# A recommendation tower on one core: the first late table prepared ahead of the first products, a fourth late table, and early ids spread once for two engines

## The chip, the cores and the metric

The kernel runs on one core of a Trainium2 chip. The metric is the device time of one execution in microseconds, the median of several runs. An execution's own time is longer than the span of its profile, since something lies around the span.

## The reference

For each of 512 samples, 26 embedding rows of 128 numbers are taken from 26 tables by the sample's ids. With the dense row x they make 27 fields; all 351 products of two different fields go, with x, into a small network:

```python
e = jnp.stack([tbl_0[ids[:, 0]], ..., tbl_25[ids[:, 25]]], axis=1)
combined = jnp.concatenate([dense[:, None, :], e], axis=1)
interactions = jnp.einsum('bfd,bgd->bfg', combined, combined)
z = jnp.concatenate([dense, interactions[:, iu, ju]], axis=1)   # upper triangle
h = jnp.concatenate([z, dense], axis=1)
h = jnp.maximum(h @ W_top1 + b_top1, 0.0)     # 607 x 512
h = jnp.maximum(h @ W_top2 + b_top2, 0.0)     # 512 x 256
y = h @ W_top3                                # 256 x 1
```

The tables have 1,000, 1,250, 12,500 or 125,000 rows.

## The kernel before, in words

The batch is worked in four tiles (t) of 128 samples. Each sample's fields are wanted as columns of the buffer `CT` (128 numbers down, samples and fields across). There are two ways into it.

**Gathered fields.** POOL (GpSimd) issues one indirect DMA for each field and tile (L309), 128 rows of 512 bytes. They come in six groups a tile (`GROUPS`). TensorE transposes a group into one of two banks (`transposes`, L357), and DVE or ACT, by `BY_ACT`, copies it into `CT` (`group`, L584 and L746).

**Looked-up fields.** Seven small tables (`ONEHOT`, 1,000 rows each) are loaded whole by SP (`load_table`, L245), on 125 partitions with 8 rows each, into four buffers `tab` (`TABS`): table i + 4 waits until the low part of table i is made. Field i is looked up for all 512 samples at once:

- `spread_ids` (L367): TensorE spreads the 512 ids of the table over 125 partitions of a PSUM bank. It does so twice, into bank `pI` for DVE and bank `pJ` for ACT.
- DVE compares the ids with the row numbers for six of the eight row blocks, in two instructions (L822). ACT makes the other two (`one_hot`, L593) from |row - id| (two Abs, L600) and one Relu (L605).
- ACT rounds the table to fp32r (`high_part`, L659), and DVE makes the rest (`low_part`, L799, four instructions, L805).
- TensorE multiplies: 8 matmuls of high, 8 of low (`look_up`, L378), and ACT copies the result into `CT` (`rows_found`, L588).

The order is written out by hand on each engine. On TensorE: transposes of a group (`FIRST_GROUPS`), look-up i, spread i + 2. On ACT: high i, one-hot i, rows found i - 1, group. On DVE: one-hot i, low i, group.

**Late tables.** The fields of `LATE` are gathered for tiles 0 and 1 (`EARLY`) and looked up for the 256 samples of tiles 2 and 3 (`spread_late_ids` L399, `late_one_hot` L829, `look_up_late` L410: 10 row blocks, so 20 matmuls, `late_rows_found` L666). Tables of this kind have numbers 7 to 9 in the list of looked-up tables (`NOH` is 7). Table 7 is looked up in tile 1's time, 8 and 9 in tile 2's. Their ids and results stand in halves of PSUM banks, `LATE_IDS` and `LATE_FOUND`, that the products also use, so that waits on `merged` stand ahead.

**Products and network, for each tile.** `products` (L500) makes four sets of 32 samples (`product_set`, L426, 128 matmuls in all, L437). For each set ACT copies a part into `MG` (`base_columns`, L608) and DVE merges the other (`merge`, L750, L753). When all four are merged, 16 moves carry them into `Z`, shared by DVE and ACT (`move`, `ACT_MOVES` is ACT's number of them for each tile). Then `layer1` (L510: L443 dense part with `w1s`, the sum of the two halves of `w1x`, made by DVE at L858; L450 the products' part with weights `w1z`), `hidden1` (ACT L643, DVE L783), `layer2` (L461), `hidden2`, `layer3`. In tile 1's time TensorE runs: products 0, transposes (1, 0) and (1, 1), late look-up 0, transposes (1, 2), half of layer 1 of tile 0, transposes (1, 3), the other half, transposes (1, 4) and (1, 5), a fill of idle matmuls (`fill`, L455), products 1. Here transposes (1, 2) wait for group (1, 0) to be copied out, and the products of a tile wait for its groups 4 and 5.

**SP's queue.** One queue carries ids, tables 0 to 3, then for tables 4 to 6 a table and a third of the 60 small pieces of `w1z` (`load_pairs`, L254), table 7, both halves of `w1x` (L275, L276), tables 8 and 9, `w2`, two biases and `w3` (L281 to L283).

Of the kernel before, what the change touches and what calls it, by code (L numbers as in the profile page):

```python
# [20 lines left out]
NOH = len(ONEHOT)  # L21

LATE = [12, 21, 22]
# [3 lines left out]
ROWS = {1: 1000, 12: 1250, 13: 1000, 18: 1000, 20: 1000, 21: 1250, 22: 1250, 23: 1000, 24: 1000, 26: 1000}  # L27
# [11 lines left out]
LATE_IDS = ((4, 0), (0, 0), (0, 1))  # L39
LATE_FOUND = ((5, 0), (1, 0), (2, 0))  # L40
# [24 lines left out]
ACT_MOVES = (12, 8, 8)  # L65
# [30 lines left out]
def dlrm_tower(nc, dense, ids, ids_by_table, tables, w1, b1, w2, b2, w3, out):  # L96
# [3 lines left out]
    with ctx:  # L100
# [60 lines left out]
        pJ = [pS[:, 2 + i, :] for i in range(2)]  # L161
# [41 lines left out]
        spread_act = sem("spread_act")  # L203
# [39 lines left out]
        @block.sync  # L243
        def _(sp):
            def load_table(i):  # L245
                if i >= TABS:
                    sp.wait_ge(low_ready, i - TABS + 1)
                n = KT[i] * DIM
                for part in (slice(0, 120), slice(120, PT)):
                    sp.dma_start(tab[part, i % TABS, 0:n],  # L250
                                 tables[LOOKED[i] - 1].rearrange("(p k) d -> p (k d)", k=KT[i])[part, :]
                                 ).then_inc(tab_in[i], 16)

            def load_pairs(pieces):  # L254
                for b, f, parts, n, row in pieces:
                    p0, k = PAD * (b // KZ) + f, b % KZ
                    src = w1[row:row + parts * n, :]
                    if n == 1:
                        sp.dma_start(w1z[p0:p0 + parts, k, :], src).then_inc(wz_in, 16)  # L259
                    else:  # L260
                        sp.dma_start(w1z[p0:p0 + 1, k:k + n, :], src.rearrange("(o n) h -> o n h", o=1)).then_inc(wz_in, 16)  # L261

            sp.dma_start(ids_sb[:, :, :], ids.rearrange("(t p) f -> p t f", p=P)).then_inc(ids_in, 16)
            sp.dma_start(idt[:, :], ids_by_table[:, :]).then_inc(idt_in, 16)
            load_table(0)
            sp.dma_start(dense_sb[:, :, :], dense.rearrange("(t p) d -> p t d", p=P)).then_inc(dense_in, 16)
            for i in range(1, TABS):
                load_table(i)
            sp.wait_ge(w1z_zero, 1)
            each = -(-len(pieces) // (NOH - TABS))  # L270
            for i in range(TABS, NOH):
                load_table(i)
                load_pairs(pieces[(i - TABS) * each:(i - TABS + 1) * each])
            load_table(NOH)
            sp.dma_start(w1x[:, 0, :], w1[0:DIM, :]).then_inc(wx_in, 16)  # L275
            sp.dma_start(w1x[:, 1, :], w1[DIM + PAIRS:2 * DIM + PAIRS, :]).then_inc(wx_in, 16)  # L276
            load_table(NOH + 1)
            load_table(NOH + 2)
            sp.dma_start(w2_sb[:, :, :], w2.rearrange("(m p) n -> p m n", p=P)).then_inc(w2_in, 16)
            with nc.allow_non_contiguous_dma(reason="a few hundred bias and weight words"):  # L280
                sp.dma_start(b1_sb[:, :], b1.rearrange("(m p) -> p m", p=P)).then_inc(small_in, 16)  # L281
                sp.dma_start(b2_sb[:, :], b2.rearrange("(m p) -> p m", p=P)).then_inc(small_in, 16)
                sp.dma_start(w3_sb[:, :], w3.rearrange("(m p) o -> p (m o)", p=P)).then_inc(small_in, 16)  # L283
            sp.wait_ge(y_ready, TILES)
            sp.dma_start(out.rearrange("b o -> o b"), y[:, :]).then_inc(out_done, 16)
            sp.wait_ge(out_done, 16)
# [61 lines left out]
        def _(pe):  # L348
# [18 lines left out]
            def spread_ids(i):  # L367
# [3 lines left out]
                if i >= 2:  # L371
                    pe.wait_ge(onehot_ready, 2 * (i - 1))
                nc.tensor.matmul(pI[i % 2][0:PT, :], column, idr[:, :], start=True, stop=True).then_inc(spread, 1)  # L373
                if i >= 2:
                    pe.wait_ge(away_ready, i - 1)
                nc.tensor.matmul(pJ[i % 2][0:PT, :], column, idr[:, :], start=True, stop=True).then_inc(spread_act, 1)  # L376
# [22 lines left out]
            def spread_late_ids(j):  # L399
                if j == 0:  # L400

                    pe.wait_ge(onehot_ready, 2 * NOH)
                else:

                    pe.wait_ge(merged, 2 * SETS)
# [4 lines left out]
            def look_up_late(j):  # L410
                i = NOH + j
                n = KT[i]
                pe.wait_ge(high_ready, i + 1)
# [12 lines left out]
            def product_set(t, r):  # L426
# [3 lines left out]
                if n == GRAM_BANKS - 1:  # L430

                    pe.wait_ge(found_ready, NOH + 1)
                for q in range(PER_SET):
# [88 lines left out]
            transposes(1, 1)  # L522
            look_up_late(0)
# [10 lines left out]
            fill(3, SETS)  # L534
# [6 lines left out]
            spread_late_ids(1)  # L541
            spread_late_ids(2)
            layer1(1)
            transposes(2, 1)
            look_up_late(1)
            transposes(2, 2)
            transposes(2, 3)
            look_up_late(2)
# [31 lines left out]
        def _(act):  # L580
# [12 lines left out]
            def one_hot(i):  # L593
                act.wait_ge(spread_act, i + 1)
# [3 lines left out]
                for a in range(KA):  # L598
                    k = n - KA + a
                    last = nc.scalar.activation(away[:, a, :], pJ[i % 2][0:PT, :], ACT.Abs, bias=rows_of(i)[:, k:k + 1], scale=-1.0)  # L600
                last.then_inc(away_ready, 1)
                act.wait_ge(away_ready, i + 1)
# [67 lines left out]
            for i in range(NOH):  # L670
                if i == 0:
                    one_hot(i)
                high_part(i)
                if i == 0:
                    act.wait_ge(xT_ps, 1)
                    copy(xT[:, :], pT[1][:, :, :].rearrange("p t b -> p (t b)")).then_inc(xT_ready, 1)
                else:
                    one_hot(i)
                if i == 1:
                    act.wait_ge(xT_ready, 1)  # L680
                    copy(all_columns(0), by_quadrant(xT[:, :])).then_inc(x_field, 1)
                if i >= 1:
                    rows_found(i - 1)
                for g in FIRST_GROUPS.get(i, ()):
                    if BY_ACT[g]:
                        group(0, g)
            act.wait_ge(found_ps, NOH)
# [3 lines left out]
            high_part(NOH)  # L691
# [10 lines left out]
            groups(1, (0, 1))  # L702
            late_rows_found(0)
            high_part(NOH + 1)
            groups(1, (2, 3))
            high_part(NOH + 2)
            groups(1, (4, 5))
            hidden1(0)
# [4 lines left out]
            move(1, 1, 2)  # L713
            groups(2, (0, 1))
            hidden1(1)
            late_rows_found(1)
            groups(2, (2, 3))
            late_rows_found(2)
# [19 lines left out]
        def _(dve):  # L738
# [77 lines left out]
            for i in range(NOH):  # L816
                dve.wait_ge(spread, i + 1)
                if i >= 2:
# [10 lines left out]
            def late_one_hot(j):  # L829
                i = NOH + j  # L830

                dve.wait_ge(spread_late, NL if j else 1)
# [19 lines left out]

            late_one_hot(0)
            for r in range(SETS):
                merge(0, r)
            low_part(NOH)
            dve.wait_ge(wx_in, 32)
            nc.vector.tensor_tensor(w1s[:, :], w1x[:, 0, :], w1x[:, 1, :], ALU.add).then_inc(w1s_ready, 1)  # L858
            groups(1, (0, 1))
            move(0)  # L860
            groups(1, (2, 3))
            hidden1(0)
            low_part(NOH + 1)
# [9 lines left out]
            late_one_hot(1)  # L873
            late_one_hot(2)
            hidden1(1)
            groups(2, (2, 3))
# [48 lines left out]
```

## Time and profile before

| what | value |
|---|---|
| runs, us | 113.13, 114.37, 113.06 (median 113.13) |
| the profiled execution, us | 114.2 |
| its span, us | 112.4 |
| mean granted TensorE clock | 1.00 |
| TensorE matmul busy | 101.3 us, 90% |
| weight load busy | 86.4 us, 77% |
| DVE busy | 78.7 us, 70% |
| ACT busy | 69.0 us, 61% |
| POOL busy | 71.0 us, 63% |
| DMA | 12.40 MB, mean 110 GB/s |

Busy time is a share of the span. The profiled execution is one run of its own; its own time lies 1.8 us over its span.

### The profile page before, as it was taken

Reading aid. Unit: us, or ns where it says so; the run is one execution under the profiler, and the core shown is the slowest. Engines: PE = TensorE matmul, PEld = TensorE weight load, DVE = VectorE, ACT = ScalarE, POOL = GpSimd, SP = SyncE. Lnnn points to the kernel's source line nnn. Section 1 sums busy time; section 2 is a strip of 40 time slices with the busy share of each in tenths; the row PEclk is TensorE's granted clock in tenths of the full one; section 3 lists DMA queues with packets and bytes.
Section 4 is the critical chain, followed back from the end, with each engine's and each line's share of the span. In section 5 each row is a group of like instructions: output and inputs, shape, how many; then the busy total and the mean of one; then the engine's idle time right before and its main releaser. Section 6 shows DMA issues by size and latency. Waiting matters only on the chain.

```text
span 112.4 us, 2688 instructions
## 1 busy us (share of the span) xinstructions
PE 101.3 (90%) x1045; PEld 86.4 (77%) x1045; DVE 78.7 (70%) x149; ACT 69.0 (61%) x126; POOL 71.0 (63%) x82
## 2 busy tenths in 40 slices
PE   3968999999999999974998998999699898899993
PEld 3726866868677887954998987999699796798991
DVE  4798999899999975559778489985348524079211
ACT  7498988969998953079994372066338605257021
POOL 4577677777777787777777677767776774000000
DMA  3999999987648999994221212121221221000000
GB/s 48 228 242 232 214 198 188 183 194 181 171 71 220 227 195 227 201 253 91 80 63 47 51 48 70 47 53 47 69 54 47 47 69 48 6 0 6 0 0 1
DMA packets 7275, 12.40 MB, mean 110 GB/s; under 512 B 3292, under 2 KB 4316, under 8 KB 7251
## 3 DMA queue, kind: packets, MB, share of 16 engines
q1 hardware_dynamic: 5023, 7.65, 31.3%
q0 software_dynamic: 2240, 4.59, 17.3%
q8 instruction: 8, 0.13, 0.5%
q14 instruction: 4, 0.03, 0.1%
HBM read 12.23 MB, written 0.00 MB: 109 GB/s over the span
## 4 chain that ended last, share of the span: by engine, by line
PE 40%; SPq 17%; DMA 16%; DVE 11%; ACT 8%; issue 6%; POOL 1%; POOLq 0%; DVEq 0%; ACTq 0%
DMA tab<-in_tbl_dram 13%; PE pS L450 12%; PE pS L437 9%; SPq L259 8%; SPq L261 7%; PE pS L417 5%; DVE Z L744 4%; PE pT L364 3%; PE pS L443 3%; DVE MG L753 3%; DVE low L805 3%; DMA rows<-in_tbl_dram,ids_sb 2%; PE pT L482 2%; SPq L250 2%; ACT high L582 2%
## 5 line engine op out<-in xcount | busy, mean ns | idle before, releaser
L309 POOL DMA_INDIRECT rows<-in_tbl_dram,ids_sb x70 | 69.6, 994 | 22.3 <-issue 19.8
L822 DVE TENSOR_TENSOR onehot<-row_f,pS 125x1536 fp32r<-125x1536 f32 x14 | 23.8, 1741 | 0.6 <-PE pS L373 0.6
L437 PE MATMUL pS<-CT 128*64 128x54 f32 x512 | 15.8, 222 | 1.6 <-ACT CT L582 1.6
L437 PEld LDWEIGHTS pS<-CT 128*64 128x64 f32 x512 | 15.3, 138 | 2.3 <-ACT CT L582 1.5
L386 PE MATMUL pS<-onehot,high 125*128 125x512 f32 x56 | 16.4, 439 | 0.6 <-ACT high L582 0.6
L582 ACT COPY CT<-pT 128x512 f32<-128x512 f32 (+2 forms) x12 | 10.9, 906 | 8.6 <-PE pT L364 8.6
L805 DVE TENSOR_TENSOR low<-tab,high 125x256 fp32r<-125x256 f32 (+1 forms) x40 | 15.0, 433 | 0.4 <-ACT high L582 0.4
L450 PE MATMUL pS<-Z,w1z 128*128 128x128 f32 x112 | 15.0, 277 | 0.2 <-ACT Z L582 0.2
L386 PE MATMUL pS<-onehot,low 125*128 125x512 f32 x56 | 14.2, 395 | 0.0
L753 DVE COPY_PREDICATED MG<-mask,pS 128x208 f32<-128x208 int32 x16 | 5.9, 390 | 11.6 <-ACT MG L582 11.6
L450 PEld LDWEIGHTS pS<-Z,w1z 128*128 128x128 f32 x112 | 13.6, 192 | 0.5 <-DVE Z L740 0.3
L386 PEld LDWEIGHTS pS<-onehot,high 125*128 125x128 f32 x56 | 11.0, 208 | 3.6 <-ACT high L582 1.0
L582 ACT CAST high<-tab 125x1024 fp32r<-125x1024 f32 (+1 forms) x10 | 11.2, 1119 | 4.0 <-DMA tab<-in_tbl_dram 4.0
L740 DVE COPY CT<-pT 128x384 f32<-128x384 f32 (+3 forms) x12 | 9.3, 772 | 6.1 <-PE pT L364 6.1
L582 ACT COPY CT<-pS 128x512 f32<-128x512 f32 (+3 forms) x11 | 9.4, 876 | 5.9 <-PE pS L386 4.1
L386 PEld LDWEIGHTS pS<-onehot,low 125*128 125x128 f32 x56 | 10.7, 190 | 2.6
L364 PE MATMUL pT<-ident,rows 128*128 128x128 f32 x70 | 11.1, 279 | 0.8 <-DMA rows<-in_tbl_dram,ids_sb 0.8
L582 ACT COPY Z<-MG 27x128 f32<-27x128 f32 (+1 forms) x37 | 10.2, 276 | 2.6 <-DVE MG L753 2.1
L582 ACT COPY MG<-pS 128x224 f32<-128x224 f32 x16 | 5.2, 349 | 8.7 <-PE pS L437 8.0
L364 PEld LDWEIGHTS pT<-ident,rows 128*128 128x128 f32 x70 | 7.9, 141 | 3.2 <-issue 1.7
L837 DVE TENSOR_TENSOR onehot<-row_f,pS 125x1280 fp32r<-125x1280 f32 x6 | 8.6, 1481 | 2.2 <-PE pS L407 2.2
L600 ACT ACTIVATE away<-pS,row_f 125x512 f32<-125x512 f32 x14 | 8.8, 683 | 1.4 <-PE pS L376 1.4
(57 smaller groups left out, 110.5 us busy)
## 6 DMA issues: line engine op xcount, KB each, us to landing
tab<-in_tbl_dram SPq DMA_DIRECT2D x7, 480.0 KB
tab<-in_tbl_dram SPq DMA_DIRECT2D x3, 600.0 KB
rows<-in_tbl_dram,ids_sb POOLq DMA_INDIRECT x70, 3.7
w1x<-in_W_top_dram SPq DMA_DIRECT2D x2, 256.0 KB, 11.4
w_sb<-in_W_top_dram SPq DMA_DIRECT2D x1, 512.0 KB, 19.6
w1z<-in_W_top_dram SPq DMA_DIRECT2D x14, 26.0 KB
dense_sb<-in_r_dense_output_dram SPq DMA_DIRECT2D x1, 256.0 KB, 4.6
w1z<-in_W_top_dram SPq DMA_DIRECT2D x16, 4.0 KB
```

The lines of the kernel that those rows point to most:

```text
L259: sp.dma_start(w1z[p0:p0 + parts, k, :], src).then_inc(wz_in, 16)
L309: pool.indirect_dma_start(out=rows[t % 2][:, PLACE[f], :], out_offset=None, in_=tables[f - 1][:, :], in_offset=bass.IndirectOffsetOnAxis(a ...
L364: last = nc.tensor.transpose(pT[i % 2][:, n, :], rows[t % 2][:, PLACE[f], :], ident[:, :])
L386: last = nc.tensor.matmul(pF[i % 2], part[:, i % 2, k * DIM:(k + 1) * DIM], onehot[:, i % 2, k, :], start=(part is high and k == 0), stop= ...
L437: last = nc.tensor.matmul(gram_bank(t, r)[HALF * h:HALF * (h + 1), :, :, q], both.rearrange("p c f -> p (c f)"), both[:, :, 0:FIELDS], sta ...
L450: last = nc.tensor.matmul(layer1_block(t, m), w1z[:, k, m * P:(m + 1) * P], Z[t % 2][:, :, k, :], start=False, stop=(k == KZ - 1))
L582: return nc.scalar.copy(dst, src)
L600: last = nc.scalar.activation(away[:, a, :], pJ[i % 2][0:PT, :], ACT.Abs, bias=rows_of(i)[:, k:k + 1], scale=-1.0)
L740: return nc.vector.tensor_copy(dst, src)
L753: nc.vector.copy_predicated(merged_columns(t, r, SHIFT), keep, gram_bank(t, r)[:, :, 0:SHIFT, :]).then_inc(merged, 1)
L805: last = nc.vector.tensor_tensor(low[:, i % 2, cols], tab[:, i % TABS, cols], high[:, i % 2, cols].bitcast(fp32), ALU.subtract)
L822: nc.vector.tensor_tensor(onehot[:, i % 2, ks, :], rows_of(i)[:, ks, None].to_broadcast(shape), pI[i % 2][0:PT, None, :].to_broadcast(shap ...
```

## The change

- `LATE` gets a fourth table, field 17 (1,250 rows), which so is looked up and no longer gathered for tiles 2 and 3. The late tables are now numbers 7 to 10. Late look-up 1 moves from tile 2's time into tile 1's, in place of the fill; 2 and 3 are in tile 2's.
- Table 7 is issued by SP ahead of the last third of the weight pieces. ACT makes its high part before the last early rows are copied, DVE its low part before the late one-hot. Tables 9 and 10 are issued behind `w2`, the biases and `w3`.
- An early table's ids are spread once, into `pI`. ACT's Abs (`away_from`) reads the bank first, and DVE's one-hot waits for it. ACT's order becomes: away i + 1, rows found i - 1, high i + 1, Relu i + 1, group.
- DVE makes 6 of tile 0's moves (4 before), ACT 10 (12 before), and DVE's moves come ahead of group (1, 0).

```diff
-LATE = [12, 21, 22]
+LATE = [12, 21, 22, 17]
-LATE_IDS = ((4, 0), (0, 0), (0, 1))
-LATE_FOUND = ((5, 0), (1, 0), (2, 0))
+LATE_IDS = ((4, 0), (1, 0), (0, 0), (0, 1))
+LATE_FOUND = ((5, 0), (0, 0), (1, 0), (2, 0))
-ACT_MOVES = (12, 8, 8)
+ACT_MOVES = (10, 8, 8)
...
             for i in range(TABS, NOH):
                 load_table(i)
+                if i == NOH - 1:
+                    load_table(NOH)
                 load_pairs(pieces[(i - TABS) * each:(i - TABS + 1) * each])
-            load_table(NOH)
...
             load_table(NOH + 1)
-            load_table(NOH + 2)
...
+            load_table(NOH + 2)
+            load_table(NOH + 3)
...
                 if i >= 2:
+                    pe.wait_ge(away_ready, i - 1)
                     pe.wait_ge(onehot_ready, 2 * (i - 1))
                 nc.tensor.matmul(pI[i % 2][0:PT, :], column, idr[:, :], start=True, stop=True).then_inc(spread, 1)
-                if i >= 2:
-                    pe.wait_ge(away_ready, i - 1)
-                nc.tensor.matmul(pJ[i % 2][0:PT, :], column, idr[:, :], start=True, stop=True).then_inc(spread_act, 1)
...
+                elif j == 1:
+                    pe.wait_ge(merged, 1)
...
+                if j == 1:
+                    pe.wait_ge(merged, SETS)
...
+                if n == 2 * GRAM_BANKS - 1:
+                    pe.wait_ge(late_ready, 2)
...
             transposes(1, 1)
+            spread_late_ids(1)
             look_up_late(0)
...
-            fill(3, SETS)
+            look_up_late(1)
             products(1)
...
-            spread_late_ids(1)
             spread_late_ids(2)
+            spread_late_ids(3)
             layer1(1)
             transposes(2, 1)
-            look_up_late(1)
+            look_up_late(2)
             transposes(2, 2)
             transposes(2, 3)
-            look_up_late(2)
+            look_up_late(3)
...
+            def away_from(i):
+                act.wait_ge(spread, i + 1)
...
+                    last = nc.scalar.activation(away[:, a, :], pI[i % 2][0:PT, :], ACT.Abs, ...)
                 last.then_inc(away_ready, 1)
...
+            for i in range(1, NOH):
+                if i + 1 < NOH:
+                    away_from(i + 1)
+                rows_found(i - 1)
+                if i + 1 < NOH:
+                    high_part(i + 1)
+                    one_hot(i + 1)
...
+            high_part(NOH)
             act.wait_ge(found_ps, NOH)
...
-            high_part(NOH)
...
             groups(1, (0, 1))
+            high_part(NOH + 1)
             late_rows_found(0)
-            high_part(NOH + 1)
             groups(1, (2, 3))
             high_part(NOH + 2)
+            hidden1(0)
             groups(1, (4, 5))
-            hidden1(0)
+            late_rows_found(1)
...
             move(1, 1, 2)
+            high_part(NOH + 3)
             groups(2, (0, 1))
...
             for i in range(NOH):
                 dve.wait_ge(spread, i + 1)
+                dve.wait_ge(away_ready, i + 1)
...
+            low_part(NOH)
             late_one_hot(0)
             for r in range(SETS):
                 merge(0, r)
-            low_part(NOH)
             dve.wait_ge(wx_in, 32)
             nc.vector.tensor_tensor(w1s[:, :], w1x[:, 0, :], w1x[:, 1, :], ALU.add).then_inc(w1s_ready, 1)
+            move(0)
             groups(1, (0, 1))
-            move(0)
+            late_one_hot(1)
             groups(1, (2, 3))
+            low_part(NOH + 1)
             hidden1(0)
-            low_part(NOH + 1)
             groups(1, (4, 5))
...
-            late_one_hot(1)
             late_one_hot(2)
+            late_one_hot(3)
             hidden1(1)
+            low_part(NOH + 3)
```

## Rows read from the trace of the kernel before

**Rows 1.** The page, groups by line: busy, mean ns | idle before.
```profile
L309 POOL DMA_INDIRECT rows<-in_tbl_dram,ids_sb x70 | 69.6, 994 | 22.3 <-issue 19.8
```

**Rows 2.** The chain that ended last: start us, us, what.
```profile
32.66 14.93 DMA tab<-in_tbl_dram
...
60.70 3.96 PE pS L437 x128
...
76.80 2.37 PE pS L417 x20
...
93.30 2.51 DMA rows<-in_tbl_dram,ids_sb
```

**Rows 3.** Timeline 0 to 45 us, first look-ups: start, us, instruction, idle before.
```profile
5.18 3.42 DVE L822 TENSOR_TENSOR onehot<-row_f,pS 125x1536 fp32r<-125x1536 f32 x2 [0.63 <-PE pS L373]
...
5.60 1.27 ACT L600 ACTIVATE away<-pS,row_f 125x512 f32<-125x512 f32 x2 [1.43 <-PE pS L376]
...
8.94 3.70 PE L386 MATMUL pS<-onehot,high 125*128 125x512 f32 x8 [0.64 <-ACT high L582]
...
8.99 1.43 DVE L805 TENSOR_TENSOR low<-tab,high 125x256 fp32r<-125x256 f32 x4 [0.39 <-ACT high L582]
...
12.10 1.97 PEld L386 LDWEIGHTS pS<-onehot,low 125*128 125x128 f32 x8
...
14.43 0.49 PE L373 MATMUL pS<-idr,pick 26*125 26x512 f32 x1
...
15.01 3.41 DVE L822 TENSOR_TENSOR onehot<-row_f,pS 125x1536 fp32r<-125x1536 f32 x2
```

**Rows 4.** The same timeline, end of the first stage; last two from 43 on.
```profile
20.25 0.87 DVE L740 COPY CT<-pT 128x384 f32<-128x384 f32 x1 [0.48 <-PE pT L364]
...
39.22 1.41 DVE L805 TENSOR_TENSOR low<-tab,high 125x256 fp32r<-125x256 f32 x4
...
40.77 1.82 PEld L386 LDWEIGHTS pS<-onehot,low 125*128 125x128 f32 x8
...
43.49 3.94 PE L437 MATMUL pS<-CT 128*64 128x54 f32 x128 [0.16 <-ACT CT L582]
43.54 2.88 DVE L837 TENSOR_TENSOR onehot<-row_f,pS 125x1280 fp32r<-125x1280 f32 x2 [2.16 <-PE pS L407]
```

**Rows 5.** Timeline 43 to 80 us, tile 1.
```profile
50.47 3.52 ACT L582 COPY Z<-MG 27x128 f32<-27x128 f32 x12 [0.61 <-DVE MG L753]
...
51.89 0.72 DVE L858 TENSOR_TENSOR w1x<-w1x 128x512 f32<-128x512 f32 x1
...
52.53 0.82 DVE L740 COPY CT<-pT 128x384 f32<-128x384 f32 x1
...
53.51 0.63 PE L364 MATMUL pT<-ident,rows 128*128 128x128 f32 x4
...
57.03 0.61 DVE L783 TENSOR_SCALAR h<-pS,b_sb 128x128 f32<-128x128 f32 x2 [1.52 <-DMA w_sb<-in_W_top_dram]
...
59.13 0.60 PE L364 MATMUL pT<-ident,rows 128*128 128x128 f32 x4
```

**Rows 6.** w1x's issue; both halves' landings; a window (last: PEclk, DMA share, GB/s).
```profile
33.45 0.43 SPq L276 DMA_DIRECT2D w1x<-in_W_top_dram  x1
...
DMA to landing us min/median/max: 6.4/6.4/6.4
...
DMA to landing us min/median/max: 16.4/16.4/16.4
...
31.00:33.00 2.00, 2.00 (x10) 1.62 (x9) 2.00 (x3) 1.97 (x4) 1.39 (x3) 1.00 0.19 57
```

**Rows 7.** Timeline 80 to 113 us, last transposes of tile 3.
```profile
92.58 0.49 PE L364 MATMUL pT<-ident,rows 128*128 128x128 f32 x3
...
95.86 0.33 PE L364 MATMUL pT<-ident,rows 128*128 128x128 f32 x1 [0.47 <-DMA rows<-in_tbl_dram,ids_sb]
```

More of the change, by code:

```diff
@@ L26 @@
 PT = 125
-ROWS = {1: 1000, 12: 1250, 13: 1000, 18: 1000, 20: 1000, 21: 1250, 22: 1250, 23: 1000, 24: 1000, 26: 1000}
+ROWS = {1: 1000, 12: 1250, 13: 1000, 17: 1250, 18: 1000, 20: 1000, 21: 1250, 22: 1250, 23: 1000, 24: 1000, 26: 1000}
 KT = [ROWS[f] // PT for f in LOOKED]
@@ L160, in dlrm_tower @@
         pI = [pS[:, 4 + i, :] for i in range(2)]
-        pJ = [pS[:, 2 + i, :] for i in range(2)]
         pF = [pS[:, i, :] for i in range(2)]
@@ L202, in dlrm_tower @@
         spread = sem("spread")
-        spread_act = sem("spread_act")
         spread_late = sem("spread_late")
@@ L591, in rows_found @@
                 copy(all_columns(f), by_quadrant(pF[i % 2])).then_inc(found_ready, 1)
-            def one_hot(i):
-                act.wait_ge(spread_act, i + 1)
+            def away_from(i):
+                act.wait_ge(spread, i + 1)
                 n = KT[i]
@@ L599, in one_hot @@
                     k = n - KA + a
-                    last = nc.scalar.activation(away[:, a, :], pJ[i % 2][0:PT, :], ACT.Abs, bias=rows_of(i)[:, k:k + 1], scale=-1.0)
+                    last = nc.scalar.activation(away[:, a, :], pI[i % 2][0:PT, :], ACT.Abs, bias=rows_of(i)[:, k:k + 1], scale=-1.0)
                 last.then_inc(away_ready, 1)
+            def one_hot(i):
+                n = KT[i]
                 act.wait_ge(away_ready, i + 1)
@@ L668, in late_rows_found @@
                 copy(all_columns(LATE[j], EARLY), by_quadrant(late_found(j))).then_inc(late_ready, 1)
[L670 to L683, printed above, removed]
+            away_from(0)
+            high_part(0)
+            one_hot(0)
+            act.wait_ge(xT_ps, 1)
+            copy(xT[:, :], pT[1][:, :, :].rearrange("p t b -> p (t b)")).then_inc(xT_ready, 1)
+            away_from(1)
+            high_part(1)
+            one_hot(1)
+            act.wait_ge(xT_ready, 1)
+            copy(all_columns(0), by_quadrant(xT[:, :])).then_inc(x_field, 1)
+            for i in range(1, NOH):
[5 more added lines that the diff above has]
+                    one_hot(i + 1)
                 for g in FIRST_GROUPS.get(i, ()):
@@ L713, in _ @@
             move(1, 1, 2)
+            high_part(NOH + 3)
             groups(2, (0, 1))
             hidden1(1)
-            late_rows_found(1)
+            late_rows_found(2)
             groups(2, (2, 3))
-            late_rows_found(2)
+            late_rows_found(3)
             groups(2, (4, 5))
@@ L830, in late_one_hot @@
                 i = NOH + j
-                dve.wait_ge(spread_late, NL if j else 1)
+                dve.wait_ge(spread_late, NL if j >= 2 else j + 1)
                 dve.wait_ge(found_ps, i - 1)
```

## The prediction, before the result was known

> **What bounds the kernel now.** I read the page's shares first, then the chain of work that ended last, then the timeline along it. TensorE is busy for 90% of the span and POOL issues a gather almost without a break: 70 of 994 ns with 0.3 us between, 1.25 us a gather over most of the run [rows 1]. The chain [rows 2] shows where each of them sets the pace, and the timeline of the stage around each step of it shows what stood beside it. In the middle it stands on the DMA of the first late table (number 7 of the looked-up ones): its data come 14.93 us after the issue, at 47.6, and only then can ACT split it. At the end it stands on a gather: the one issued at 93.30 lets the last transpose start only at 95.86 [rows 7]. Between, from the products of tile 1 at 60.70 on, the chain is TensorE with the short merges and moves, and I take that part as rigid: what the products of tile 1 gain or lose, TensorE carries to tile 3. The first stage (seven early tables) is read on DVE: its one-hots and low parts run back to back from 8.99 to 40.6 but for one gap of 0.48 [rows 3, 4].
>
> **Part 1, the shared ids bank, first stage.** Seven second spreads go from TensorE and `away_from` and `one_hot` share one bank with DVE, in turn. Removed: 7 matmuls of about 0.3 us. Five lie in the steady loop, so TensorE gains about 1.5 us, but that is worth nothing there while DVE is the bound: the last low part ends at 39.22 + 1.41 = 40.63, and TensorE's low matmuls that need it start at 40.77, a slack of 0.14 [rows 4].
> Added: DVE waits for ACT's two Abs before each one-hot. For table 0 ACT can start when DVE did, at 5.18, needs 1.27, so DVE starts at about 6.5 and ends at 9.94; the low part started at 8.99 before, as high was late by 0.39, and high is now in time. Lag 0.95 [rows 3]. For table 2 the wait comes after the spread at 14.43: 14.43 + 0.49 + 0.06 + 1.25 + 0.05 = 16.28, where DVE started at 15.01. Lag 1.27. The gap of 0.48 before the first transposed group at 20.25 takes that much back, as its transposes are earlier now. Lag 0.78. From table 3 on away(i+1) comes some 1.8 us after the end of look-up i-1, and DVE reaches it 0.3 to 1 us later, so nothing is added. The lag goes into the end of the last look-up less the 0.14 of slack, with 0.1 for ACT's later copy of the fourth group (the transposes of group 6 wait for it): the first products start at 43.49 + 0.73 = 44.22. Bounds: 0 (if DVE's wait were wholly free) and 2.4. The upper end is the pace of TensorE: its first eight matmuls of a look-up took from 8.94 to 12.10, 0.40 us each, against 0.29 for the eight that follow, up to the spread at 14.43, gap included [rows 3]: near the lower of its two levels (1.2 GHz) and then the upper (2.4), though the mean granted clock is given as 1.00. If the new stall of 0.4 us inside the first look-up keeps the slow pace for 8 more, that is 8 x 0.2 = 1.6 more.
>
> **Part 2, the first late table ahead.** SP issues it behind table 6, before the third share of the weight pieces, at about 27 and not at 32.3 (the chain's step begins at 32.66, [rows 2]); ACT splits it at about 41.3, DVE makes its low part at 42.6 to 44.2, in time that both spent idle (DVE's next one-hot waited 2.16 for its ids till 43.54 [rows 4]). DVE then has the one-hot (2.88, [rows 4]) at 44.3 to 47.1 and the merges up to 48.9, the last behind the fourth set's copy; before, w1's sum came only at 51.89 [rows 5], behind low part and merges. The late look-up (2.37 us, [rows 2]) runs at 49.2 to 51.6 without a hole. All other things equal, DVE would go on from 48.96 with w1's sum, 0.64 (51.89 to 52.53), six moves of 0.293 (ACT's rate, 12 in 3.52) and the group, 0.7, to 52.1, and TensorE's third transposes start at 52.2 and not at 53.51: 1.3 earlier. ACT's ten moves end at 51.95, no limit.
> But w1's sum also waits for w1x. SP issued its second half at 33.45 and it landed 16.4 later, at 49.85 [rows 6]; DVE did not see it, being at work till 51.89. The change puts a table in front of it that was in front of it already, so nothing goes from the work ahead of it. Bounds for its landing: 40 (6.4 after the issue, which the first half took) and 50.8 (SP is 0.9 later with table 4, as the first low part is). I take 49.85, the row. Then: sum to 50.5, six moves to 52.3, group (1, 0) to 53.0, transposes (1, 2) at 53.1, 0.4 earlier than before, not 1.3. This wait also hides up to 0.9 us more lag of the first stage.
>
> **Part 3, the fourth late table.** Two gathers go, one of tile 2 and one of tile 3: 2 x 1.25 = 2.5 us off POOL's chain, which is the wait at the end: the last transpose could start at 93.36 [rows 7]. Also two transposes of 0.11. Added on TensorE: one spread (hidden behind the late look-up's inputs) and one late look-up of 2.37 in tile 1, in place of the fill of 3 (six records, 0.67); the hole of about 0.46 that stood between that fill and the products is covered. From transposes (1, 2) to (1, 4) the distance is 59.13 - 53.51 = 5.62 [rows 5]. New: 53.1 + 5.62 + 0.44 + 2.36 = 61.5 against 60.70, so 0.8 later. DVE's one-hot (2.9) and low part (1.7) for it lie ahead of 58.8 and are needed at 60.3. High and low of table 10 (1.3 and 1.7) fall behind move 1 on ACT and behind hidden1 on DVE, where both next wait for TensorE's transposes: I cost them at nothing, and at 1.7 if that cover were gone.
> Tables 9 and 10 now stand behind w2 and the small loads. DVE saw the small loads at 57.03 [rows 5], 7.2 after w1x, with two tables and w2 between; I share that out as 2.2 a table, so the small loads come at about 54.8 and table 9 at 57.0. ACT wants it at 57.2, ahead of group (1, 5) and hidden1, and these must be done by 61.5; a split is 1.3, hidden1 and the group 1.3 more. I cost it at nothing, and it would cost something only from 59.0 on.
>
> **The sum.** Products of tile 1: +0.8. Tile 2: one transpose less, -0.11. Tile 3 unhindered by gathers: transposes (3, 2) at 92.58 + 0.8 - 0.11 = 93.27; 0.34 for them, 0.33 for the three of group 3, fill 0.67, 0.11, fill 0.45: the last transpose at 95.15, after its data (93.4). Before 95.86: 0.7 us gained [rows 7]. The tail is untouched. Span 112.4 - 0.7 = 111.7. The profiled execution took 114.2, 1.8 outside the span, and gives 113.5; the median of the three runs, 113.13, is 1.07 below it, so I forecast 112.4.
>
> **Rivals.**
> A. w1x lands early (before 49.0). For it: the DMA engines stood at a share of 0.19 from 31 to 33 [rows 6], and the table now goes in ahead of that. Against: its 16.4 us to landing came after that lull, as with the table in front of it. Then products of tile 1 at 60.6, the last transpose at 94.25, gain 1.6: 111.5.
> B. The gathers stay the bound. TensorE's part is then shorter than I work out by at least another 0.9, for instance since the order of tile 1 leaves no wait at all. Gain 2.5: 110.6. Against: the added look-up is 2.37 of real work.
> C. Slower: the first stage. TensorE keeps the slow pace through the first look-ups; DVE and ACT read the ids in turn, so each one-hot is behind by it. Price 0.2 us a matmul. 0.9 of it is hidden by w1x's landing and 0.7 is the forecast gain: it decides from 1.6 us (8 slow matmuls) on; with 14 it is 2.8 and gives 114.3. For it: 16 slow matmuls would only be what the first eight did. Against: look-up 0 starts 0.6 earlier.
> D. Table 9 lands two shares late, at 60.5, and ACT stands in front of group (1, 5): 1.5 lost, and the gain of 0.7 with it: 113.9. Against: it is one table's share more than the queue's own pace gives.
> The measurement of this kernel can tell about 2%, 2.3 us, from no change.
>
> **How the numbers follow.** Forecast 0.45, its own range 111.9 to 113.0; A 0.25; B 0.12; C 0.1; D 0.08. Under 110.87 (over 2% faster) lies most of B: 0.11. Over 115.4 only a worse C: 0.03. Within 2%: 0.86. The range reaches to A and half of B below and to most of C and D above: 110.8 to 113.8.
>
> **What would show it.** Right: DVE's first one-hot at about 6.5, the third at 16.3; ACT's high of table 7 before 43; first products near 44.2; no stall in the first late look-up; DVE waits for the DMA of w1x at about 49 to 49.9; products of tile 1 at 61.5; no DMA wait at the last transposes; a last gather ending near 91.7. Wrong: products of tile 1 before 60.5 (A or B) or after 62.5 (C or D); the chain still on a gather at the end (B); the first one-hot at 5.2.

## The result, and the profile after

The change makes the kernel slower, by about 1%: the medians of 20 runs each are 115.0 us against 114.28, and the ratio is 1.0115, with a 95% interval of 1.0086 to 1.0145. The runs of one kernel spread widely (112.8 to 116.2 for the kernel before), so all ratios and median spans here are taken over the fast runs alone, those within 1.5% of the same kernel's fastest, which is why the ratio is not that of the two medians. A second measurement on another chip gave 1.0118 (1.0073 to 1.0162). The forecast was 112.4 us, with a range of 110.8 to 113.8. The profiled execution took 114.9 with a span of 112.7, where it was 114.2 and 112.4.

So the difference has two parts. The median span rises from 111.9 to 112.9 (second measurement), and what lies outside the span from 1.81 to 2.19 us. The profile can show the first part only, and of that this one execution shows 0.3.

The chain that ended last is another one: it stands on POOL's gathers from the start to 53.19, and then on one landing.

```profile
53.19 6.54 DMA rows<-in_tbl_dram,ids_sb
...
59.78 0.44 PE pT L364 x2
60.22 2.30 PE pS L421 x20
62.52 3.90 PE pS L444 x128
```

The gather issued at 53.19 is the last of tile 1. It lets TensorE transpose only at 59.78, 6.54 us on. In the kernel before the chain met its gather only at the end [rows 2].

The first stage in the timeline (start, us, instruction, idle before); it answers to [rows 3, 4]:

```profile
5.19 1.26 ACT L608 ACTIVATE away<-pS,row_f 125x512 f32<-125x512 f32 x2 [1.00 <-PE pS L374]
...
6.59 3.42 DVE L841 TENSOR_TENSOR onehot<-row_f,pS 125x1536 fp32r<-125x1536 f32 x2 [2.04 <-ACT away L608]
...
11.94 2.25 PEld L384 LDWEIGHTS pS<-onehot,low 125*128 125x128 f32 x8
...
16.45 3.42 DVE L841 TENSOR_TENSOR onehot<-row_f,pS 125x1536 fp32r<-125x1536 f32 x2 [0.42 <-issue]
...
40.08 1.43 DVE L822 TENSOR_TENSOR low<-tab,high 125x256 fp32r<-125x256 f32 x4
...
40.38 1.31 ACT L590 CAST high<-tab 125x1280 fp32r<-125x1280 f32 x1
...
41.56 1.70 PEld L384 LDWEIGHTS pS<-onehot,low 125*128 125x128 f32 x8 [0.34 <-DVE low L822]
...
44.16 1.03 PE L444 MATMUL pS<-CT 128*64 128x54 f32 x28 [0.16 <-ACT CT L590]
```

DVE starts behind ACT's Abs at 6.59, its third one-hot stands at 16.45, and its low part of table 6 at 40.08 holds TensorE back by 0.34. The first products come at 44.16, 0.67 later than before. Table 7 is split at 40.38, long ahead of its use.

Tile 1, which answers to [rows 5]:

```profile
48.82 0.68 DVE L877 TENSOR_TENSOR w1x<-w1x 128x512 f32<-128x512 f32 x1
...
49.26 1.45 PE L421 MATMUL pS<-onehot,high 125*128 125x256 f32 x10
...
51.14 0.83 DVE L757 COPY CT<-pT 128x384 f32<-128x384 f32 x1
...
52.12 0.63 PE L364 MATMUL pT<-ident,rows 128*128 128x128 f32 x4 [0.24 <-DVE CT L757]
...
55.88 0.66 PE L364 MATMUL pT<-ident,rows 128*128 128x128 f32 x4 [0.90 <-DMA rows<-in_tbl_dram,ids_sb]
...
58.61 0.38 PE L364 MATMUL pT<-ident,rows 128*128 128x128 f32 x2
...
59.78 0.44 PE L364 MATMUL pT<-ident,rows 128*128 128x128 f32 x2 [0.79 <-DMA rows<-in_tbl_dram,ids_sb]
...
62.45 3.94 PE L444 MATMUL pS<-CT 128*64 128x54 f32 x128
```

The sum of w1 (48.82), the unbroken late look-up (49.26) and transposes (1, 2) at 52.12, 1.39 sooner than before, are Part 2 at work. Then come two stalls that the kernel before did not have: 0.90 in front of transposes (1, 3) and 0.79 in front of (1, 5), both ended by a gather's landing. Products of tile 1 start at 62.45, 1.75 later than before.

What the DMA engines did then stands in the windows (the last three columns are granted clock, DMA share and GB/s; ahead of them stand the length and the busy time, with the instructions, of PE, PEld, DVE, ACT and POOL). Beside them stands how long the five gathers issued from 48.9 to 54.5 took from issue to landing. The changed kernel's windows:

```profile
48.00:52.00 4.00, 3.88 (x32) 3.34 (x28) 3.34 (x9) 3.21 (x12) 3.08 (x4) 1.00 0.76 188
52.00:56.00 4.00, 2.98 (x25) 2.82 (x26) 4.00 (x4) 2.75 (x3) 3.08 (x4) 1.00 0.98 216
56.00:60.00 4.00, 3.21 (x29) 2.97 (x29) 2.83 (x9) 2.87 (x4) 3.09 (x4) 1.00 0.30 82
```

The landings of these gathers in the changed kernel (tile `rows`, 49 to 55 us):

```profile
DMA to landing us min/median/max: 3.8/6.5/7.6
```

The windows of the kernel before:

```profile
48.00:52.00 4.00, 1.80 (x14) 1.35 (x12) 2.85 (x9) 3.33 (x11) 3.08 (x4) 1.00 0.84 210
52.00:56.00 4.00, 3.92 (x30) 3.57 (x31) 3.44 (x7) 3.88 (x10) 3.09 (x4) 1.00 0.26 68
56.00:60.00 4.00, 4.00 (x38) 4.00 (x37) 2.66 (x7) 3.28 (x4) 3.08 (x4) 1.00 0.23 62
```

And its landings:

```profile
DMA to landing us min/median/max: 3.1/3.6/5.3
```

From 52 to 56 the kernel before moved 68 GB/s, little but gathers; the changed kernel moves 216 at a share of 0.98. These are tables 9 and 10, which SP issues at 47.98, behind w2 and the small loads. SP's timeline in the changed kernel shows why so late:

```profile
36.74 3.08 SPq L279 DMA_DIRECT2D b_sb<-in_b_top_dram  x1
39.86 6.57 SPq L280 DMA_DIRECT2D b_sb<-in_b_top_dram  x1
46.47 1.47 SPq L281 DMA_DIRECT2D w_sb<-in_W_top_dram  x1
47.98 1.94 SPq L248 DMA_DIRECT2D tab<-in_tbl_dram  x4
```

Issuing the two small bias loads and `w3` held SP from 36.74 to 47.94, 11.2 us, and the tables stood behind them. So from 45 to 48 the DMA engines were at a share of 0.32 (0.96 in the kernel before), and the tables' bytes came later, on top of the last gathers of tile 1. The median landing of these gathers goes from 3.6 to 6.5 us. The kernel before had slow landings too (5.0 to 6.6 us for the gathers issued from 44 to 48, at a DMA share of 0.97), but its transposes came late enough not to wait for them. The Trainium skill (DMA: Bandwidth & Descriptors, Queues, rings and completion order) says that a DMA engine takes turns between the queues that have work for it; the landings agree: the gathers come from POOL's queue and the tables from SP's, and beside a busy SP queue a gather took 6.5 us where it took 3.6.

Tile 3, which answers to [rows 7]:

```profile
91.12 0.95 POOL L309 DMA_INDIRECT rows<-in_tbl_dram,ids_sb  x1 [0.30 <-issue]
...
94.16 0.82 PE L364 MATMUL pT<-ident,rows 128*128 128x128 f32 x6
...
95.66 0.30 PE L364 MATMUL pT<-ident,rows 128*128 128x128 f32 x1
...
96.24 0.27 PE L364 MATMUL pT<-ident,rows 128*128 128x128 f32 x1
...
97.18 3.94 PE L444 MATMUL pS<-CT 128*64 128x54 f32 x128 [0.22 <-ACT CT L590]
```

The last gather is issued 2.2 us sooner (93.30 before), and no transpose waits for one. But TensorE itself comes only now, and the products of tile 3 begin at 97.18 (96.86 before).

### The profile page after: what moved, and what is told of

Same layout as the page of the kernel before. It is cut to its first block, busy times and chain, and to the rows that moved or that the text cites. A ratio compares the mean times of both kernels' runs of the same rounds, so it can differ in the third digit from the quotient of the medians.

```text
span 112.7 us, 2719 instructions
## 1 busy us (share of the span) xinstructions
PE 101.7 (90%) x1051; PEld 86.3 (77%) x1051; DVE 83.4 (74%) x157; ACT 69.6 (62%) x126; POOL 69.3 (61%) x80
## 4 chain that ended last, share of the span: by engine, by line
POOL 34%; PE 33%; issue 13%; DMA 8%; DVE 8%; ACT 3%; DVEq 0%; POOLq 0%
POOL rows L309 34%; PE pS L444 9%; PE pS L457 8%; PE pS L421 6%; DMA rows<-in_tbl_dram,ids_sb 6%; DVE Z L761 4%; PE pT L364 2%; PE pS L450 2%; DMA ids_sb<-in_ids_dram 2%; DVE MG L770 2%; PE pS L476 2%; ACT Z L590 2%; PE pT L457 2%; PE pS L466 1%; ACT MG L590 1%
## 5 line engine op out<-in xcount | busy, mean ns | idle before, releaser
L309 POOL DMA_INDIRECT rows<-in_tbl_dram,ids_sb x68 | 67.9, 998 | 21.8 <-issue 20.4
L384 PE MATMUL pS<-onehot,high 125*128 125x512 f32 x56 | 17.1, 447 | 0.4 <-DVE onehot L841 0.4
L822 DVE TENSOR_TENSOR low<-tab,high 125x256 fp32r<-125x256 f32 (+1 forms) x44 | 16.7, 445 | 0.0
L590 ACT COPY CT<-pT 128x512 f32<-128x512 f32 (+3 forms) x12 | 10.3, 860 | 7.6 <-PE pT L364 7.4
L384 PE MATMUL pS<-onehot,low 125*128 125x512 f32 x56 | 14.7, 406 | 0.0
L770 DVE COPY_PREDICATED MG<-mask,pS 128x208 f32<-128x208 int32 x16 | 6.2, 392 | 11.2 <-ACT MG L590 11.0
L590 ACT COPY CT<-pS 128x512 f32<-128x512 f32 (+3 forms) x12 | 10.1, 857 | 6.0 <-PE pS L421 3.9
L590 ACT CAST high<-tab 125x1024 fp32r<-125x1024 f32 (+1 forms) x11 | 12.6, 1145 | 0.6 <-DMA tab<-in_tbl_dram 0.4
L856 DVE TENSOR_TENSOR onehot<-row_f,pS 125x1280 fp32r<-125x1280 f32 x8 | 11.5, 1484 | 0.1
L590 ACT COPY Z<-MG 27x128 f32<-27x128 f32 (+1 forms) x35 | 9.6, 275 | 2.4 <-DVE MG L770 2.0
```

The source lines that it names most:

```text
L309: pool.indirect_dma_start(out=rows[t % 2][:, PLACE[f], :], out_offset=None, in_=tables[f - 1][:, :], in_offset=bass.IndirectOffsetOnAxis(a ...
L384: last = nc.tensor.matmul(pF[i % 2], part[:, i % 2, k * DIM:(k + 1) * DIM], onehot[:, i % 2, k, :], start=(part is high and k == 0), stop= ...
L590: return nc.scalar.copy(dst, src)
L770: nc.vector.copy_predicated(merged_columns(t, r, SHIFT), keep, gram_bank(t, r)[:, :, 0:SHIFT, :]).then_inc(merged, 1)
L822: last = nc.vector.tensor_tensor(low[:, i % 2, cols], tab[:, i % TABS, cols], high[:, i % 2, cols].bitcast(fp32), ALU.subtract)
L856: nc.vector.tensor_tensor(late_onehot(i)[:, ks, :], rows_of(i)[:, ks, None].to_broadcast(shape), late_ids(j)[0:PT, None, :].to_broadcast(s ...
```

## The experiments

Three theories went into them. **G**: tables 9 and 10 share the DMA engines with tile 1's last gathers. **B**: the first stage's lag from the shared bank is carried to the end. **L**: the added late look-up costs its time in tile 1 whatever waits. **T** came up later, from profiles in which ACT waits for table 6. Ratios are to the kernel before, run beside each version on the same chip; different groups of versions ran on different chips. A profile shows one execution, and the executions of one kernel differ by more than most of the effects below, so the ratios decide and the profiles only show where the time went in that execution.

**A fifth of the bytes of tables 9 and 10.**

```diff
-                    sp.dma_start(tab[part, i % TABS, 0:n], ...[part, :]
+                    first = 1024 if i >= NOH + 2 else 0
+                    sp.dma_start(tab[part, i % TABS, first:n], ...[part, first:n]
```

> The changed kernel, with the loads of tables 9 and 10 cut to their last 256 of 1,280 columns (a fifth of the bytes); what the last two late look-ups find is then not the table's. Nothing else is moved. Theory G (the two tables share the DMA engines with tile 1's last gathers, which therefore land late): the stalls of TensorE at transposes (1, 3) and (1, 5), 0.90 and 0.79 in the changed kernel, go; products of tile 1 at 61.2 to 61.6 and not 62.45; about 1 us less than the changed kernel, so 1.000 to 1.005 against the kernel before. Theory L (the added late look-up itself costs the time in tile 1): stalls may go, but products of tile 1 stay at 62 or later, ratio 1.01.

Measured 0.9934 (0.9895 to 0.9972), a median span of 111.4: the direction is G's, and the gain is larger than G gave it (1.000 to 1.005). TensorE's products in the timeline:

```profile
45.54 3.94 PE L445 MATMUL pS<-CT 128*64 128x54 f32 x128 [0.15 <-ACT CT L591]
...
61.67 3.94 PE L445 MATMUL pS<-CT 128*64 128x54 f32 x128
```

Between first products and products of tile 1 lie 16.13 us, against 18.29 in the changed kernel, and no line between them names a gather. The bytes are what costs. The 61.67 is late because the first products are (45.54 and not 44.16): in this execution ACT waited 2.0 us for table 6.

**Table 9 ahead of w2 again.**

```diff
             load_table(NOH + 1)
+            load_table(NOH + 2)
             sp.dma_start(w2_sb...
...
-            load_table(NOH + 2)
             load_table(NOH + 3)
```

> The changed kernel, with table 9 issued where the kernel before had it, ahead of w2; table 10 stays behind the small loads. Theory G: half of the traffic leaves the 48 to 56 us stretch; the stalls at (1, 3) and (1, 5) shrink from 1.7 together to under 0.9; 0.5 to 1 us less than the changed kernel. If the gathers wait for whatever the queue holds, early or late, the stalls only move to earlier groups and the time stays (ratio 1.01).

0.9997 (0.9953 to 1.0042). As G has it; the time did not stay. In its profile one gather wait is left, 0.32 us at (1, 5), and 16.74 us lie between the two sets of products.

**Two banks.** The two matmuls, `spread_act` and `pJ` come back and `dve.wait_ge(away_ready, i + 1)` goes.

> The changed kernel, with the early ids spread twice again, into a bank for each engine, and DVE not waiting for ACT's Abs. The first products come at 43.5 and not 44.16. Theory G: tile 1 waits for its gathers all the same, so the products of tile 1 stay at 62.2 to 62.5 and the time is that of the changed kernel within 0.2 us. Theory B (the first stage's lag of 0.67 us is carried to the end): products of tile 1 at 61.8, 0.6 to 0.7 us less.

1.0008 (0.9965 to 1.0052), span 112.0. That gains more than G allowed, and by the number it is nearer to B. But the trace does not show B's way (TensorE's timeline):

```profile
43.51 3.94 PE L448 MATMUL pS<-CT 128*64 128x54 f32 x128 [0.16 <-ACT CT L594]
...
55.85 0.66 PE L366 MATMUL pT<-ident,rows 128*128 128x128 f32 x4 [1.53 <-DMA rows<-in_tbl_dram,ids_sb]
...
61.44 3.94 PE L448 MATMUL pS<-CT 128*64 128x54 f32 x128
```

The first products are at 43.51, yet (1, 3) still waits till 55.85, as before the edit (55.88). What went is the stall at (1, 5). SP issued tables 9 and 10 at 45.66 here, 2.3 us sooner than in the changed kernel's profile, so that they may have been out of the way of the last gather; but that gather was also issued 0.64 us sooner (53.19 in the changed kernel), as POOL's timeline has it, and this profile does not separate the two:

```profile
52.55 0.94 POOL L311 DMA_INDIRECT rows<-in_tbl_dram,ids_sb  x1 [0.31 <-issue]
```

**Late look-up 1 in tile 2.**

```diff
-            look_up_late(1)
+            fill(3, SETS)
             products(1)
...
             layer1(1)
+            look_up_late(1)
             transposes(2, 1)
```

> The changed kernel, with late look-up 1 run in tile 2's time (behind layer 1 of tile 1) and the fill of 3 back in its old place; its one-hot is still made in tile 1. Theory G: the stalls at (1, 3) and (1, 5) stay as they are, products of tile 1 start at about 60.8, and tile 2 gets the 2.35 us back, so the time is the changed kernel's or up to 0.6 more (the fill's 0.67 is added). Theory L: tile 2 has cover for it, and the time falls by 1 us or more.

The excerpt shows the order on TensorE only. The result of look-up 1 also moves to another PSUM bank, ACT copies it out later, and the waits on it move along. Measured 1.0205 (1.0148 to 1.0262), span 114.6. L had forecast a gain and got a loss. It is worse than G allowed as well, because another wait is in it: DVE's one-hot for late look-up 3 needs the buffer of look-up 1 and stood 3.5 us for it, and TensorE then stood 0.52 for DVE inside look-up 3. In the profile the products of tile 1 come at 60.64, with a gather's wait of 0.96 at (1, 3) still ahead of them, and those of tile 2 at 83.81, 23.2 us on, against 19.4 in the changed kernel. The look-up's own 2.35 is in these 3.8 more, so tile 2 shows no cover for it; the rest belongs to the edit and not to L.

**Two banks and table 9 together**, then **tables 5 and 6 sooner** (cuts of the weight pieces at 12, 26 and 38), alone and with both.

> The changed kernel with two banks for the early ids and table 9 ahead of w2, both edits of before together. If the lag of the first stage (theory B) and the gathers beside the late tables (theory G) are two terms that add up: 0.7 and 0.5 us of span less than the changed kernel, first products at 43.5, stalls at (1, 3) and (1, 5) under 0.5 together, ratio 0.988 to 0.995. If both edits only move the same wait: ratio 1.000, as each alone.

> The changed kernel, with the first weight pieces cut at 12, 26 and 38 and not at 20 and 40, so that tables 5 and 6 are issued some 3 and 4 us sooner, at 16.5 and 22, and table 7 at 26.6 behind 12 more pieces. Theory T (in many executions table 6 lands behind ACT's first free moment, 36.2, because SP issues it 0.9 later than before and table 7 stands right behind it): no wait of ACT for table 6, the executions lie closer together, and the span falls by 0.3 to 0.8. If table 6 matters in few executions only: no difference beyond 0.2.

> Two banks, table 9 ahead of w2, and tables 5 and 6 sooner. If the three terms B, G and T add up, this is the fastest: ratio 0.982 to 0.99; its gathers (68) end near 91.7 and then set the end of tile 3's transposes, so not below 0.978.

Measured 0.9966 (0.9915 to 1.0017), 1.0104 (1.0069 to 1.0140) and 0.9988 (0.9944 to 1.0032). The first adds up only weakly; its profile has no gather's wait ahead of the products of tile 1 (16.18 us between the two sets). T falls: with the tables sooner neither profile shows ACT waiting for table 6, and with that edit alone the span is still 112.8. The third misses its range of 0.982 to 0.99, and its profile has 1.52 us of a gather's wait at (1, 5) again, though table 9 is out of the way.

**The kernel before with one part of the change each.**

> The kernel before, with Part 1 of the change alone: ids spread once, DVE behind ACT's Abs, ACT's new order. First products 0.7 later, at 44.2. The kernel before waits in tile 1 for table 7 (landing at 47.6) and in tile 3 for gathers (1.4 us of slack), so a lag of 0.7 is covered: ratio 0.998 to 1.003. If the lag is carried even so (table 7, issued by the same queue 0.9 later, also lands later): 1.004 to 1.008.

> The kernel before, with two banks still, and ACT alone in the changed order (Abs of table i + 1 ahead of the rows found, high and Relu). DVE waits for nothing new. If what one bank cost the kernel before (1.0063) is DVE's later start, this is 1.000 within 0.003. If it is ACT's order (the fourth group copied later, the tables wanted sooner), it is 1.003 to 1.007 as well.

> The kernel before, with Part 2 alone: table 7 issued behind table 6, its high and low parts made ahead of the first products, 6 and 10 moves. TensorE's holes in the first late look-up (0.57 and 1.65) go, products of tile 1 at 59.5 to 60.4; but the last gathers of tile 3 stay where they are (issue at 93.3), so the end does not move: ratio 0.997 to 1.002. The time outside the span stays at 1.8.

> The kernel before, with Part 3 alone: field 17 looked up for tiles 2 and 3, late look-up 1 in tile 1 in place of the fill, table 10 behind the small loads, table 7 and the ids banks as before. TensorE carries 2.4 us more in tile 1 behind the hole of table 7: products of tile 1 at 62 to 62.5, the gathers no longer wait at the end: ratio 1.002 to 1.010. If the added part of the time outside the span (1.8 before, 2.2 in the changed kernel) comes from the fourth table, it is 2.1 or more here.

| kernel before with | ratio, interval | median span | outside |
|---|---|---|---|
| Part 1, one bank (e8) | 1.0063 (1.0021 to 1.0105) | 112.9 | 1.80 |
| ACT's order only (e10) | 1.0012 (0.9957 to 1.0066) | 111.7 | 1.82 |
| Part 2, table 7 ahead (e11) | 1.0002 (0.9966 to 1.0039) | 112.1 | 1.81 |
| Part 3, fourth table (e12) | 1.0035 (1.0000 to 1.0070) | 112.2 | 1.91 |

The kernel before itself had a median span of 111.75 beside each of them. Of the expectations, the second branch came for e8 (the lag is carried) and the first for e10. The ratios of e11 and e12 lie in their ranges, but e12's 1.91 outside the span is short of the 2.1 expected if the fourth table alone made the difference. TensorE's timeline of tile 3 with Part 1 alone:

```profile
94.32 0.66 PE L362 MATMUL pT<-ident,rows 128*128 128x128 f32 x4 [1.38 <-DMA rows<-in_tbl_dram,ids_sb]
...
96.72 0.33 PE L362 MATMUL pT<-ident,rows 128*128 128x128 f32 x1 [0.45 <-DMA rows<-in_tbl_dram,ids_sb]
...
97.72 3.94 PE L433 MATMUL pS<-CT 128*64 128x54 f32 x128 [0.22 <-ACT CT L578]
```

Products of tile 1 begin at 60.69 (60.70 before), so table 7 covered the lag, but the last gather was issued at 94.16 and not 93.30, and (3, 3) and (3, 5) wait for gathers. That this is Part 1's cost is not shown: of the 0.86, 0.27 stood already ahead of the first gather (3.91 and 3.64, both behind the ids), and e10, which costs nothing by its ratio, has its last gather later still in its profile, at 94.54. ACT's order is not likely the cause, by e10, though its interval reaches 1.0066. With Part 2 alone DVE meets w1x in its timeline:

```profile
49.80 0.69 DVE L859 TENSOR_TENSOR w1x<-w1x 128x512 f32<-128x512 f32 x1 [1.01 <-DMA w1x<-in_W_top_dram]
```

TensorE's transposes (1, 2) then start at 53.13, the 53.1 of the prediction's working with that wait.

**The late tables out of the way.** Table 9 ahead of w2, and table 10 behind tile 1's last transposes:

```diff
             load_table(NOH + 1)
+            load_table(NOH + 2)
             sp.dma_start(w2_sb...
...
-            load_table(NOH + 2)
+            sp.wait_ge(transposed, 2 * NG)
             load_table(NOH + 3)
```

With two banks (e9) and with the one bank of the change (e13):

> The changed kernel with two banks and table 9 ahead of w2, and SP waiting for tile 1's last transposes before it issues table 10. Theory G: no table is in flight while tile 1's gathers land, the stalls at (1, 3) and (1, 5) are gone, products of tile 1 at 60.6 or 17.0 after the first products, and the span falls by another 0.3 to 0.5 against the same without the gate: ratio 0.990 to 0.995, clearly under 1. If the remaining time is not the gathers', the ratio stays at 0.997.

> The changed kernel with table 9 ahead of w2 and table 10 gated behind tile 1's last transposes, but with its one bank. If the two terms are separate, one bank costs here what it cost between the changed kernel and the two-bank one (0.5 to 0.75 us of span): ratio 1.000 to 1.003. If it only cost something by shifting the tables onto the gathers, the gate removes that as well: ratio 0.994 to 0.997.

0.9947 (0.9905 to 0.9989) and 0.9969 (0.9934 to 1.0004). The second ran beside the changed kernel itself, which had 1.0118 and 112.9 of span there; its own median span is 111.3. TensorE's timeline in that kernel:

```profile
44.47 3.94 PE L445 MATMUL pS<-CT 128*64 128x54 f32 x128 [0.15 <-ACT CT L591]
...
52.45 0.63 PE L365 MATMUL pT<-ident,rows 128*128 128x128 f32 x4 [0.26 <-DVE CT L758]
...
55.14 0.60 PE L365 MATMUL pT<-ident,rows 128*128 128x128 f32 x4
...
57.81 0.60 PE L365 MATMUL pT<-ident,rows 128*128 128x128 f32 x4
...
60.63 1.55 PE L445 MATMUL pS<-CT 128*64 128x54 f32 x46
```

Its windows:

```profile
48.00:52.00 4.00, 4.00 (x43) 3.62 (x38) 3.36 (x10) 2.93 (x11) 3.09 (x4) 1.00 0.33 77
52.00:56.00 4.00, 3.74 (x34) 3.58 (x33) 3.97 (x4) 3.26 (x5) 3.09 (x4) 1.00 0.24 64
56.00:60.00 4.00, 4.00 (x38) 4.00 (x37) 4.00 (x12) 3.16 (x5) 3.08 (x4) 1.00 0.28 60
```

And the landings of its five gathers issued from 48.9 to 54.5:

```profile
DMA to landing us min/median/max: 2.4/2.9/3.9
```

No wait for a gather is left; these land in 2.9 us; 16.16 us lie between the two sets of products. 1.6 us of span come back by the place of two tables in one queue, on the same chip, with everything else of the change in place. With two banks and the gate (e9) the timeline of tile 3 on TensorE has a gather's wait again, of 0.52:

```profile
94.04 0.33 PE L367 MATMUL pT<-ident,rows 128*128 128x128 f32 x1 [0.52 <-DMA rows<-in_tbl_dram,ids_sb]
...
95.69 2.51 PE L449 MATMUL pS<-CT 128*64 128x54 f32 x79 [0.22 <-ACT CT L595]
```

And DVE meets w1x in tile 1:

```profile
48.47 0.69 DVE L880 TENSOR_TENSOR w1x<-w1x 128x512 f32<-128x512 f32 x1 [0.38 <-DMA w1x<-in_W_top_dram]
```

> The changed kernel itself, on the chip of this call: 1.009 to 1.014 if the first measurement holds here, with 0.3 to 0.4 us of the difference outside the span.

As told above: 1.0118, with about 0.4 of the 1.4 us outside the span. Its profile has a gather's wait of 2.0 us ahead of the products of tile 1.

**One bank, but not for table 0.** On the kernel before, table 0's ids are spread a second time for ACT.

> The kernel before with one bank, but table 0's ids spread a second time for ACT, so that DVE starts at 5.2 and table 4 is issued at 10.5 as before; the waits of tables 1 to 6 stay, and with them the lag of the first products (about 0.4 to 0.7). If SP's later queue is what costs: 1.000 to 1.003. If the waits of the later tables do: 1.005 to 1.008, as with one bank throughout.

1.0064 (1.0023 to 1.0104), as with one bank throughout. So table 0's wait is not what costs; those of tables 1 to 6 are left, by exclusion. No profile shows where they cost it: in this one the products of tile 1 come at 60.48 and the last gather is issued at 93.14, as in the kernel before.

## Why the prediction was wrong

I forecast 0.7 us faster, by a sum over TensorE, and 112.4 us. Measured 115.0, 2.6 above it. Of these, 1.15 are not the change's: I put the forecast on a median of three runs, 113.13, and the kernel before has 114.28 over twenty. The other 1.4 are the change, which lost 0.7 by the medians where I had it gain 0.7. Point by point:

- **The first stage was right.** One-hot at 6.5 (6.59), third at 16.28 (16.45), first products at 44.22 (44.16). No matmul stayed slow beyond the first eight and a little (the low ones began at 11.94), so rival C did not come.
- **Part 2 was right in the case without w1x** (transposes (1, 2) at 52.2; 52.12), and too careful in its value: w1x, issued at 34.41, landed 13.4 us later, at 47.8, and did not hold DVE at 48.82. So the 49.85 that I took missed by 2 us here; in e11 it came, and the sum waits until 49.80. Here rival A's condition held, which by my working gave products of tile 1 at 60.6.
- **The step that failed** is the one on the queue: "Tables 9 and 10 now stand behind w2 and the small loads ... I cost it at nothing". I priced the move for who reads the tables, ACT at 57.2, and not for who shares the DMA engines while they fly. I also took their place in time from when loads landed and not from when SP could issue them; in the kernel before SP already stood 12.9 us at its two bias loads. With it failed the distance of 5.62 from transposes (1, 2) to (1, 4), taken over from a trace whose DMA engines were at a share of 0.23 to 0.26 then: it measured 6.49, and 0.79 more at (1, 5). Products of tile 1 stood at 62.45, 1.85 behind the 60.6 of rival A's working. e1 (bytes taken away) and e13 (the two tables moved) both give these back: the same distance is 5.36 in each, and no gather's wait follows.
- **Part 3 was right at the end**: no transpose of tile 3 waits for a gather. But that is worth something only if TensorE arrives sooner; by e12 the fourth table alone does not gain either.
- **Rival D came near the cause and missed the victim.** It named table 9's landing, with ACT as its victim. ACT split table 9 at 57.69 without a wait for it; it was the flight of tables 9 and 10, and the victims were the gathers.
- **Outside the span** I carried over 1.8 unchanged. It became 2.19, over a quarter of the loss; no row that I read bears on it, and its cause is open.

How much of the change's loss is Part 1's is less plain. On the kernel before it costs 0.6%, and its undoing gains 1.1% in the changed kernel (two chips); but with the gate there is 0.1 us of span between one bank (111.3) and two (111.2, on another chip). In the two profiles with the gate the lead of two banks is there at first and is then used up by other waits: first products at 43.33 against 44.47, those of tile 1 at 60.23 against 60.63 after the wait for w1x, those of tile 3 at 95.69 against 95.45 after the wait for a gather. The traces fit that in the changed kernel one bank acts by the time at which SP issues the late tables (47.98, and 46.88 in e14's execution, against 45.66 with two banks), but no run changes that time alone. What the 0.6% of e8 and e15 consists of stays open.

## What to carry to other kernels

When a load is moved in a queue, price it twice: for its reader at the new place, and for every other transfer that is in flight in the new stretch, with the window's DMA share of the trace before as a warning: where it was low, as 0.26 here, the stretch's timing may rest on that. And look at what the issuing engine has to issue ahead of it, for here small loads held SP for 11.2 us and set when the tables flew. A stretch taken over from a trace as "rigid" is rigid only with the traffic that it had. And a transfer nobody needs soon can be gated on the event that ends the crowded stretch. Here that costs one wait; with table 9 back ahead of w2 it turned a slower kernel (1.0118) into one that is not slower (0.9969), and with two banks one that is half a per cent faster than the kernel before (0.9947, with an interval up to 0.9989).

## What was not expected of the hardware

The time outside the span (medians over a kernel's executions) depends on the kernel: 1.80 to 1.83 in the kernel before and in all its versions without the fourth table (with one bank or two), 1.91 with the fourth table alone, 1.96 to 2.08 in the four versions with Parts 2 and 3 and two banks, and 2.18 to 2.21 in all seven measurements of versions with one bank and the fourth table. What it consists of no experiment here tells.

POOL's issue of a gather took 0.94 or 0.95 us for most gathers, in busy stretches too. In the changed kernel 9 of 68 took over 1 us and up to 1.87 (40.46, at a DMA share of 0.99 from 40 to 45), and only one of the nine came after 60 us. The kernel before has the same 1.87 once. These few long issues stretch the chain of gathers by about 3.5 us in each kernel, an estimate from the sum of the issues less 0.945 us each. That the loads cause them is likely by where they lie, and no run here isolates it.

Issuing a bias load of 512 or 256 numbers held SP for 2.1 to 8.4 us (4.52 and 8.38 in the kernel before, 3.08 and 6.57 in the changed one), where a late table's two loads took 0.7 to 2.9 us. What makes an issue long no run here isolates.
